# A fused scan stage: when its inputs, its output weights and its turned B, C and logarithms are handled

### Which function is being tuned?

```python
def step(h, inp):                                  # the scan, per token
    dA_t, x_t, dt_t, B_t, C_t = inp
    h = h * dA_t[:, :, None, None] + jnp.einsum('bh,bhp,bn->bhpn', dt_t, x_t, B_t)
    return (h, jnp.einsum('bhpn,bn->bhp', h, C_t))
...
y = (y + D[None, None, :, None] * xs).reshape(b, l, D_INNER) * _silu(z)
y = y * jax.lax.rsqrt(jnp.mean(y * y, axis=-1, keepdims=True) + 1e-05) * norm_w
y = y @ W_out
t = y / jnp.sqrt(1.0 + y * y)
x = x + t @ W_nl + b_nl + x                        # x: the normalised input inside the layer
x = x + 0.5 * _L1_ffn_ref(_layernorm(x, axis=-1), ...)   # folded into one matrix M before
```

### What does the change do?

- SyncE issues `norm_w`, `wo` blocks 0 to 4, the gates of chunks 0 and 1 and the inputs of chunks 1 and 2 before the loop; blocks 5 to 12 follow in step 0, 13 to 15 in step 1. Before, inputs 2 stood behind blocks 0 to 7 and inputs 3 behind blocks 8 to 15.
- GpSimd issues the loads of W_nl (`wn`) in step 0 and of M (`wm`) in step 3; before, both ahead of the loop.
- ScalarE folds `wo` block by block between its other work of steps 0 and 1 instead of eight at the end of each; blocks 0 to 4 are folded before the loop.
- `turn_bc` and `copy_bc` of chunk n+2 are done late in step n (of chunk 1: before the loop) instead of those of chunk n+1 at the start of step n, and `decay` and `scores` of chunk n+1 move to the very start of step n, in front of `y(n, 0)`.

```diff
@@ SyncE
+            def load_wo(w):
+                if w >= NX:
+                    h.wait_ge(*wo_fold(w - NX))
+                h.dma_start(out=x_of(w), in_=dr["w_out"][w * 128:(w + 1) * 128, :]
+                            ).then_inc(*wo_in[w % NX].inc)
...
+            h.dma_start(out=nw, in_=dr["normw_pp"]).then_inc(*small[4].inc)
+            for w in range(3):
+                load_wo(w)
             load_sz(0)
             load_xs(1)
-            h.dma_start(out=nw, in_=dr["normw_pp"]).then_inc(*small[4].inc)
+            load_wo(3)
+            load_wo(4)
+            load_sz(1)
+            load_xs(2)
             for n in range(NI):
-                if n < 2:
-                    for w in range(n * 8, n * 8 + 8):
-                        if w >= NX:
-                            h.wait_ge(*wo_fold(w - NX))
-                        h.dma_start(out=x_of(w), in_=dr["w_out"][w * 128:(w + 1) * 128, :]
-                                    ).then_inc(*wo_in[w % NX].inc)
-                        if n == 0 and w == 1:
-                            load_sz(1)
+                for w in (range(5, 13) if n == 0 else range(13, 16) if n == 1 else ()):
+                    load_wo(w)
                 if n == 1:
                     h.dma_start(out=bnl[:, :], in_=dr["bnl_bc"]).then_inc(*small[5].inc)
                     h.dma_start(out=hb[:, :], in_=dr["bsp_bc"]).then_inc(*small[6].inc)
...
-                if n + 2 < NC:
+                if 0 < n < NC - 2:
                     load_xs(n + 2)
@@ GpSimd: the loads of wn and wm leave the prologue
             for n in range(NI):
+                if n == 0:
+                    h.dma_start(out=wn[:, :].rearrange("p (k d) -> p k d", k=8),
...
+                if n == 3:
+                    h.dma_start(out=wm[:, :].rearrange("p (k d) -> p k d", k=8),
...
@@ TensorE
             exponent(0)
+            turn_bc(1)
             for n in range(NI):
                 if nxt:
-                    turn_bc(n + 1)
+                    decay(n + 1)
+                    scores(n + 1)
                 if n < NC:
                     y(n, 0)
                     y(n, 1)
                 if xt:
                     turn_round(("xt", n - 5, 0))
                     ln.turn(h, n - 5, 2, 1)
-                if nxt:
-                    decay(n + 1)
-                    scores(n + 1)
...
                 if f:
                     spectral(n - 6, 1)
+                if n + 2 < NC:
+                    turn_bc(n + 2)
                 if nl:
                     nonlin(n - 3, 0)
@@ ScalarE: folds(...) folds these blocks
             h.activation(out=et[:, :], in_=ps[1][:, 0:256], func=AF.Exp).then_inc(*pro_a.inc)
+            h.wait_ge(*small[4](0))
+            folds(0, 1, 2)
...
             exp_e(0)
+            folds(3, 4)
             for n in range(NI):
                 if n + 1 < NC:
                     exp_l(n + 1)
+                if n == 0:
+                    folds(5, 6)
+                if n == 1:
+                    folds(13, 14)
...
                     state(n + 1, 1)
+                if n == 0:
+                    folds(7, 8)
+                if n == 1:
+                    folds(15)
...
                     exp_e(n + 1)
+                if n == 0:
+                    folds(9, 10)
...
                     ln.normal(h, n - 4)
-                if n < 2:
-                    for w in range(n * 8, n * 8 + 8):
...
+                if n == 0:
+                    folds(11, 12)
@@ VectorE
             make_gm(0)
+            copy_bc(1)
...
             for n in range(NI):
-                if nxt:
-                    copy_bc(n + 1)
...
                 if o:
                     soft(n - 2, 1)
+                if n + 2 < NC:
+                    copy_bc(n + 2)
                 if nl:
                     residual(n - 3, 0)
```

More of the change, by code:

```diff
@@ L2016, in _ @@
                             base=2, channel_multiplier=-1).then_inc(*made.inc)
[L2017 to L2020, removed]
             h.wait_ge(*small[1](0))
@@ L2032, in _ @@
             for n in range(NI):
+                if n == 0:
+                    h.dma_start(out=wn[:, :].rearrange("p (k d) -> p k d", k=8),
+                                in_=dr["w_nl"].rearrange("(k p) d -> p k d", p=128)
+                                ).then_inc(*wn_in.inc)
+                if n == 3:
+                    h.dma_start(out=wm[:, :].rearrange("p (k d) -> p k d", k=8),
+                                in_=dr["m_hbm"].rearrange("(k p) d -> p k d", p=128)
+                                ).then_inc(*wm_in.inc)
                 if 0 <= n - 4 < NC:
@@ L2318, in soft, with fold, folds @@
                 h.activation(out=o, in_=o, func=AF.Exp, scale=-0.5).then_inc(*o_act.inc)
+            def fold(w):
+                h.wait_ge(*wo_in[w % NX](w // NX))
+                h.activation(out=wo[:, w * 1024:(w + 1) * 1024], in_=x_of(w),
+                             func=AF.Identity, scale=nw[:, w:w + 1]).then_inc(*wo_fold.inc)
+            def folds(*ws):
+                for w in ws:
+                    fold(w)
             h.wait_ge(*small[0](0))
@@ L2337, in _ @@
             exp_e(0)
-            h.wait_ge(*small[4](0))
+            folds(3, 4)
             for n in range(NI):
@@ L2373, in _ @@
                     ln.normal(h, n - 4)
-                if n < 2:
-                    for w in range(n * 8, n * 8 + 8):
-                        h.wait_ge(*wo_in[w % NX](w // NX))
-                        h.activation(out=wo[:, w * 1024:(w + 1) * 1024], in_=x_of(w),
-                                     func=AF.Identity, scale=nw[:, w:w + 1]).then_inc(*wo_fold.inc)
+                if n == 0:
+                    folds(11, 12)
         @block.vector
```

### Where does the old version spend its time?

How to read it: one execution, slowest core, us unless ns; L and a number is a source line. 1 busy time by engine, 2 the same in 40 slices (tenths; PEclk the granted TensorE clock), 3 DMA queues, 4 the chain that set the end, 5 groups by cost and what they waited for, 6 DMA issues and landing times. The chain is left out here.

```text
span 4707.6 us, 69091 instructions; the slowest of 8 cores (4683.4 to 4707.6 us)
## 1 busy us (share of the span) xinstructions
PE 4251.1 (90%) x24076; PEld 2112.2 (45%) x24076; DVE 1776.9 (38%) x3210; ACT 1498.3 (32%) x2289; POOL 1382.8 (29%) x1300
## 2 busy tenths in 40 slices
PE   6999999969996999799999999899899948888888
PEld 2444444424443444344444444444466624444444
DVE  5411111016553454471111100444145435666664
ACT  2222222112221222222222221444344445554544
POOL 1111111015543420002111111333000036777775
PEclk8999999979997999899999999999999959999999
DMA  7511111163327431282111113633212161222221
GB/s 226 181 54 59 59 54 54 41 121 119 114 95 241 170 109 47 79 280 96 54 63 66 56 45 113 154 128 124 98 50 55 55 190 63 90 82 84 84 82 59
DMA packets 168237, 470.35 MB, mean 100 GB/s; under 512 B 26176, under 2 KB 50752, under 8 KB 167264
## 3 DMA queue, kind: packets, MB, share of 16 engines
q1 hardware_dynamic: 149056, 430.01, 27.0%
q0 software_dynamic: 18848, 35.93, 3.8%
HBM read 342.76 MB, written 140.18 MB: 103 GB/s over the span
## 5 line engine op out<-in xcount | busy, mean ns | idle before, releaser
L554 PE MATMUL p<-sb_f0b_xlt,sb_mamba_xlt 128*128 128x512 bf16 x2048 | 451.3, 382 | 17.3 <-DVE sb_mamba_xlt L654 9.0
L554 PE MATMUL p<-sb_f0a_xlt,sb_f0a_w 128*128 128x512 bf16 x2048 | 450.3, 382 | 17.7 <-DVE sb_f0a_w L654 9.3
L583 PE MATMUL p<-sb_f0a_w,sb_f0a_ht 128*128 128x512 bf16 x1792 | 390.9, 379 | 2.5 <-DVE sb_f0a_xr L687 2.5
L583 PE MATMUL p<-sb_f0b_w,sb_f0b_ht 128*128 128x512 bf16 x1792 | 390.9, 379 | 0.5 <-DVE sb_f0b_xr L687 0.3
L609 ACT ACTIVATE sb_f0a_ht<-p,sb_f0a_b 128x512 bf16<-128x512 f32 x256 | 175.9, 687 | 523.2 <-PE p L554 523.2
L609 ACT ACTIVATE sb_f0b_ht<-p,sb_f0b_b 128x512 bf16<-128x512 f32 x256 | 175.9, 687 | 515.8 <-PE p L554 515.7
L554 PEld LDWEIGHTS p<-sb_f0b_xlt,sb_mamba_xlt 128*128 128x128 bf16 x2048 | 200.5, 98 | 264.0 <-issue 29.0
L554 PEld LDWEIGHTS p<-sb_f0a_xlt,sb_f0a_w 128*128 128x128 bf16 x2048 | 200.3, 98 | 263.6 <-issue 28.4
L1114 PE MATMUL p<-sb_kt,sb_sm_q 128*128 128x512 bf16 (+3 forms) x1152 | 247.7, 374 | 35.9 <-DMA sb_sm_q<-q_hbm 35.8
L583 PEld LDWEIGHTS p<-sb_f0a_w,sb_f0a_ht 128*128 128x128 bf16 x1792 | 174.2, 98 | 210.8 <-issue 3.4
L583 PEld LDWEIGHTS p<-sb_f0b_w,sb_f0b_ht 128*128 128x128 bf16 x1792 | 174.3, 98 | 208.4 <-issue 0.9
(11 more groups left out here) (280 smaller groups left out, 6730.2 us busy)
## 6 DMA issues: line engine op xcount, KB each, us to landing
sb_sd_xs<-xs_hbm SPq DMA_DIRECT2D x32, 560.0 KB, 4.3
sb_f0a_ln_xin<-x SPq DMA_DIRECT2D x32, 512.0 KB, 5.4
sb_f0a_xr<-x SPq DMA_DIRECT2D x32, 512.0 KB, 4.4
xa_hbm<-sb_f0a_xr SPq DMA_DIRECT2D x32, 512.0 KB, 2.7
sb_qkv_ln_xin<-xa_hbm SPq DMA_DIRECT2D x32, 512.0 KB, 4.6
sb_sm_x<-xa_hbm SPq DMA_DIRECT2D x32, 512.0 KB, 7.2
xb_hbm<-sb_sm_x SPq DMA_DIRECT2D x32, 512.0 KB, 3.0
sb_sm_fold_w<-dft_w SPq DMA_DIRECT2D x32, 512.0 KB, 6.3
```

The lines of the kernel that those rows point to most:

```text
L554: mm = h.matmul(ps[n % 4][:, :], self.w1[:, k * 4096 + ht * 128:k * 4096 + ht * 128 + 128], xl[:, k * 512:(k + 1) * 512], start=(k == 0), ...
L583: mm = h.matmul(ps[4 + half][:, :], self.ht[:, k * 512 + i * 128:k * 512 + i * 128 + 128], self.w2[:, k * 1024 + half * 512:k * 1024 + hal ...
```

### How fast was the old version?

| | before |
|---|---|
| median of 3 runs | 4713.19 us |
| profiled execution, its own time | 4709.17 us |
| its span in the trace (slowest core) | 4707.6 us |
| spans of the eight cores | 4683.4 to 4707.6 us |
| busy share of the span | PE 90%, DVE 38%, ACT 32%, POOL 29% |
| PE busy, clock granted, 3790 to 3840 us | 17.72 of 50 us, 0.50 |
| PE busy, clock granted, 3840 to 3890 us | 17.32 of 50 us, 0.50 |
| PE busy, clock granted, 4200 to 4400 us | 169.01 of 200 us, 0.99 |

### What was predicted before the run?

The prediction took TensorE's waits to bound the stage: inputs and GpSimd's matrix at its start, VectorE freeing a bank in mid-stage. Savings of 29 + 23 = 52 us take 4713 to about 4661 us, range 4628 to 4692 us.

### Did it help?

Faster: a run takes 1.2% less time than it did.

The changed kernel takes 4650.75 and 4652.77 us, against 4708.74 to 4713.19 us before: a ratio of 0.9875 with a 95% interval of [0.9846, 0.9903], so 1.25% or some 59 us faster.

The account below looks back on a forecast made before the run.

Parts of the forecast that it names:

- The start: Start of the stage: input waits go but not all their time; chunk 2's products come about 29 us sooner.
- the 31 us of input waits: Start of the stage: TensorE's 14.19 and 16.87 us waits for inputs of chunks 2 and 3 should go.
- fold 10: ScalarE's fold that output block 15 waits for: forecast to end at about 3837 us, before at about 3866 us.
- 19.5 us as before: From fold 10's end to chunk 2's products: same 19.5 us assumed, putting chunk 2 at 3856.5 us.
- The steps: Mid-stage: VectorE's chain that frees the bank loses 0.92 us in some 25 steps, about 23 us.
- the product's wait for the exponential: VectorE's chain in mid-stage: `make_ce`'s 0.92 us wait is what leaves it; the four copies stay, only earlier.
- TensorE's remaining wait: Mid-stage wait for VectorE to free a bank: stays near 2 us, so the whole 1.89 us is not won.
- The way to end slower: Early turn and copies each add about half a microsecond per step, late W_nl and queues eat the start's gain: 4738 us.

Follow-up runs that it names:

- the early turn alone: TensorE and VectorE lists from the changed kernel, loads and folds (SyncE, GpSimd, ScalarE) from the kernel before; 4675.15 and 4675.39 us, beside 4704.86 us before.

### Why was the prediction right, and where its sum was not?

The forecast was 52 us, from 4713 to 4661 us: 29 us at the start of the stage and 23 us in its steps. The change brought 59 us, 25.8 at the start and 33.2 in the steps. The main cause of the outcome is twofold. At the start, chunk 2's products no longer wait for a bias queued behind the output weights (GpSimd's wait for it fell from 33.28 to 7.13 us). In the mid-stage steps, VectorE's product of the exponential with C starts without a wait and just ahead of GpSimd's bias addition, and so takes 1.22 instead of 1.99 us; the step fell from 25.80 to 24.55 us. The two are separate: with the new loads and folds alone the start shortened by 25.0 us and the steps not at all; with B, C and logarithms turned a step ahead and nothing else changed, the rest of the stage shortened by 33.1 us and the start by 1.9.

**The start: 29 us forecast, 25.8 measured; mechanism right.** The forecast said that the 31 us of input waits would not all come back, since GpSimd cannot make chunk 2's matrix before the bias behind output block 15 has come, and block 15 waits for fold 10. With the inputs of chunks 2 and 3 early and nothing else changed, both waits vanished and only 5.6 us were won; with the biases early too, 22.4 us. Fold 10 ended at 3837.7 us, against a forecast of 3837. The mis-sized term is the way from there to chunk 2's products: 19.5 us as before were assumed, 24.3 us were measured (3837.7 to 3862.0). All of that lies ahead of the bias: its load took 12.5 us to land instead of 7.8, while W_nl's 2 MB, which the change issues in the same step at 3823.5 us, had 20.7 us on the way; that one slowed the other was not tested. Counted from the end of the conv stage, chunk 2's products came 24.4 us sooner instead of 29; another 1.4 us, which the forecast did not have, were won between them and the first projection, where the decays and scores (1.2 us) no longer stand.

**The steps: 23 us forecast, 33.2 measured; a term was missing.** In mid-stage, before the change, TensorE waited 1.89 us in each step for VectorE to free a PSUM bank. The forecast took VectorE's chain from the soft product to `last` as what frees the bank that TensorE waits for, held that the copies stay in that chain, and let only the product's wait for the exponential, 0.92 us, leave it, in some 25 steps. The chain was right: the stretch from the soft product to the gates even grew, from 4.33 to 4.44 us, as the copies are still in it. But the forecast took the product's own 1.98 us as its price. Of it 0.77 us were a wait inside the operation, for GpSimd's addition, and the change took that away too. Against it stands a new wait of 0.33 us for M's product. The sum by the two traces is 0.92 + 0.77 - 0.33 - 0.11 = 1.25 us, the 25.80 less 24.55 us that the step lost; in 22 steps that is 27.5 us. Some 4 us more lie in the two longest of these steps before, of 27.78 and 27.74 us, in which TensorE's granted clock was 0.94 (three others were at 0.94 to 0.98, within 0.4 us of the median); all of the changed kernel's last 22 are at 1.00. The forecast also said that TensorE's remaining wait there stays near 2 us. For the bank alone it fell to 0.62 us; only with 1.37 us that are now waited ahead of M's product, for ScalarE's copy of its input, is it 1.99 us, and that wait the forecast did not name.

That the product with C and GpSimd's addition of the bias exclude each other is shown from both sides. One more operation of 0.28 us on VectorE ahead of the product let GpSimd's addition start first, and the product went from 1.22 to 3.25 us and the kernel from 4650.75 to 4706.57 us. With the decays put back to their old place, and the rest of the change kept, the product started 0.10 us behind the addition and took 3.3 us, and the kernel 4716.48 us; with GpSimd's addition then cut to one column (the rest of that bias left out) the product took 1.23 us and the step 24.59 us, decays late or not. The Trainium skill says this in "SBUF — State Buffer", section "SBUF: two separate sides": VectorE and GpSimd share a pair of ports under an exclusive lock, and of an operation of VectorE with two inputs in SBUF and an operation of GpSimd that reads SBUF, whichever starts first has it for the whole instruction. By that rule the later of the two waits out the rest of the other, and for this pair the traces agree: 2.35 us of addition plus about 1 us of waiting is the 3.40 us of the changed kernel, and a product of 1.22 us started 0.10 us into an addition of 2.34 us is about the 3.32 us measured (2.34 - 0.10 + 1.22 = 3.46 at most). Another pair does not show it so plainly: in the changed kernel VectorE's next product, `make_bw`, which also reads two tiles in SBUF, starts 0.37 us into GpSimd's scaling of 2.87 us, becomes longer (1.88 instead of 1.28 us) and yet ends 0.62 us before it. Why is not shown.

**The way to end slower** was that the early turn and the copies would each put half a microsecond on every step. With both there, the stretch that holds the copies grew by 0.11 us. The real danger was elsewhere: the same change with the decays left where they were, a version that looks just as good on paper and that I expected to match it, was 66 us slower than the changed kernel. There the product starts 0.1 us too late and takes 3.3 us, and in twelve of the last 22 steps TensorE's granted clock was 0.94 in the mean, which makes a step of about 26.4 us one of about 28.

The range of 4628 to 4692 us held the measured 4650.75 us, 10 us below the predicted 4661. Part of that closeness is luck: 3 us too much at the start and 10 us too little in the steps partly cancel, and the 10 us came from effects that the forecast did not have.

### What carries over to other kernels?

An elementwise operation that takes longer than its shortest instance may have a wait inside it that no idle time shows: compare the shortest and the median duration of a line, and look at what GpSimd does in the same microseconds. Where a VectorE and a GpSimd operation fall due together, the order in which they start is part of the schedule; make it safe by a wait or by moving one of them (not tried here), rather than leave it to 0.02 us. And when inputs queue behind weights, ask of each load in the queue who needs it first: here the small bias behind the weights held more, 16.8 us, than the inputs with the visible waits, 5.6 us (in this order: the inputs first, the biases on top; the biases alone were not tried).

### What was not expected of the hardware?

Two operations of different engines that start 0.02 us apart kept their order in the changed kernel's mid-stage: in the last 22 chunks the product with C took 1.22 us each time, and 1.21 or 1.22 us in the kernel with the early turn alone. In the step that is shown both follow the same operation, the last one of the layer norm's statistics on VectorE at 4276.20 us: the product starts 1.72 us behind its start and the addition, with three short operations of GpSimd between, 1.74 us, so the margin is the difference of two ways from one start. A gain of some 33 us rested on it; with the order reversed by 0.1 to 0.2 us most steps paid, 3.2 to 3.3 us for the product in nearly all of them.

A longer wait of TensorE can cost more than itself: with the product at 3.3 us TensorE waited 2.44 us in a step, and in about every second such step its granted clock then fell to the level of 1.2 GHz for most of the next 4 us, which added 1.6 us to the step.

TensorE's granted clock was 0.50, its level of 1.2 GHz, in both 50 us stretches of the start before, where the engine was busy for a third of the time; after, it was 0.68 in the mean of the second stretch, a mixture of that level and 2.4 GHz, with the engine busy for 33.42 instead of 17.32 us. How much of the start's gain is the clock was not separated.
